# New instruction orders on all engines at the layer crossing and at the end, with eleven copies moved to ScalarE and six low parts to GpSimd

**Trace summary.** One profiled execution on the slowest core, in us unless ns is written; L12 is line 12 of the kernel. 1 busy time (PEld: TensorE's weight loads), 2 busy tenths in 40 slices (PEclk: granted clock), 3 DMA queues, 4 the chain that ended last, 5 costly groups with the idle time before them and its releaser, 6 DMA issues.

```text
span 556.1 us, 11903 instructions
## 1 busy us (share of the span) xinstructions
PE 513.3 (92%) x4206; PEld 440.6 (79%) x4206; DVE 465.6 (84%) x988; ACT 291.8 (52%) x558; POOL 171.4 (31%) x304
## 2 busy tenths in 40 slices
PE   3779898999999999999999888898999999999987
PEld 2568787898989989989889676667798888878776
DVE  3799899998888988898899989799889898968454
ACT  4767445355455545554675636662645464544522
POOL 3766633345335343344344112121111112010010
PEclk9799999999999999999999988899999999999999
DMA  8920200000000000000134110000000000000000
GB/s 278 368 82 2 76 1 1 1 2 1 2 0 0 0 0 0 0 0 0 58 87 124 58 48 1 2 2 1 11 11 2 12 1 11 2 11 2 11 11 10
DMA packets 17069, 17.92 MB, mean 32 GB/s; under 512 B 2816, under 2 KB 14208, under 8 KB 17024
## 3 DMA queue, kind: packets, MB, share of 16 engines
q1 hardware_dynamic: 16592, 16.74, 9.6%
q10 hardware_dynamic: 432, 0.59, 0.3%
HBM read 16.27 MB, written 1.05 MB: 31 GB/s over the span
## 4 chain that ended last, share of the span: by engine, by line
PE 70%; DVE 16%; issue 6%; POOL 3%; ACT 2%; DMA 1%; SPq 0%; DVEq 0%; POOLq 0%; ACTq 0%
PE bank L1914 13%; PE bank L1920 12%; PE bank L1915 11%; PE bank L1916 11%; PE bank L2017 5%; PE bank L1995 4%; PE bank L1984 4%; PE bank L2204 3%; PE bank L2187 2%; PE bank L2052 2%; PE bank L2174 2%; DMA W1raw<-in_Wv 1%; POOL rs L468 1%; DVE Mx L1402 1%; DVE ss L1224 1%
## 5 line engine op out<-in xcount | busy, mean ns | idle before, releaser
L468 POOL TENSOR_TENSOR rs<-rs,neg_half 128x4 f32<-128x4 f32 x64 | 66.1, 1033 | 5.0
L797 ACT ACTIVATE V<-bank 128x512 f32<-128x512 f32 x64 | 38.5, 602 | 33.1 <-PE bank L2187 33.1
L435 POOL TENSOR_TENSOR var<-mv,eps 128x1 f32<-128x1 f32 x32 | 6.7, 209 | 156.5 <-DVE mv L1456 101.5
L1402 DVE TENSOR_REDUCE Mx<-bank 128x4 f32<-128x512 f32 x64 | 43.8, 688 | 9.5 <-PE bank L2174 9.4
L1914 PE MATMUL bank<-W1h,xfT 128*128 128x352 f32 (+1 forms) x128 | 47.1, 368 | 3.6 <-issue 1.2
L478 POOL TENSOR_TENSOR Pr<-Pr,rinv 128x512 f32<-128x512 f32 x32 | 34.1, 1067 | 52.1 <-DVE rinv L1271 52.0
L1914 PE MATMUL bank<-W1h,xaT 128*128 128x512 f32 (+1 forms) x80 | 33.8, 422 | 9.6 <-DVE Qs L1251 5.3
L1916 PE MATMUL bank<-W1h,xfT 128*128 128x352 f32 (+1 forms) x128 | 41.4, 323 | 0.0
L1915 PE MATMUL bank<-W1l,xfT 128*128 128x352 f32 (+1 forms) x128 | 41.4, 323 | 0.0
L466 POOL TENSOR_TENSOR rs<-ss,p_eps 128x4 f32<-128x4 f32 x64 | 15.0, 235 | 78.3 <-DVE ss L1224 66.1
L1914 PE MATMUL bank<-Woh,OTh 128*128 128x256 f32 x128 | 37.3, 291 | 0.0
(11 more groups left out here) (216 smaller groups left out, 1652.2 us busy)
## 6 DMA issues: line engine op xcount, KB each, us to landing
W1raw<-in_Wq SPq DMA_DIRECT2D x9, 256.0 KB, 5.3
Woraw<-in_Wo SPq DMA_DIRECT2D x4, 512.0 KB
W1raw<-in_e_gate SPq DMA_DIRECT2D x8, 176.0 KB, 2.7
W1raw<-in_e_up SPq DMA_DIRECT2D x8, 176.0 KB, 3.0
stage<-in_WuT SPq DMA_DIRECT2D x1, 1024.0 KB
stage<-in_WgT SPq DMA_DIRECT2D x1, 1024.0 KB
stage<-in_WdT SPq DMA_DIRECT2D x1, 1024.0 KB
out_x<-X SPq DMA_DIRECT2D x8, 128.0 KB, 1.7
```

What stands on the lines that cost most here:

```text
L468: e.tensor_tensor(rs[:, cols], rs[:, cols], neg_half[:, cols], ALU.pow).then_inc(rs_done, 1)
L797: e.activation(E2[:, j % 4, :], sa_bank[:, :], ACT.Exp, scale=float(D1) ** -0.5)\
L1402: e.tensor_reduce(Mx[:, a:a + HG * (HG - 1) + 1:HG], scored[:, :] .rearrange("p (h k) -> p h k", h=HG), AX.X, ALU.max).then_inc(smax_done, 1)
```

**Old kernel.**

| what | value |
|---|---|
| median of three runs | 557.08 us (556.9 to 558.43) |
| the profiled execution's own time | 558.15 us |
| its span | 556.1 us |
| TensorE (PE) matmul busy | 513.3 us, 92% |
| VectorE (DVE) busy | 465.6 us, 84% |
| ScalarE (ACT) busy | 291.8 us, 52% |
| GpSimd (POOL) busy | 171.4 us, 31% |
| chain that ended last, by engine | PE 70%, DVE 16%, issue 6%, POOL 3%, ACT 2%, DMA 1% |

**Reference program.**

```python
x = x + tanh(g_xattn[0]) * L0_xattn(layernorm(x), ctx, Wq, Wk, Wv, Wo, gq, gk)
x = x + tanh(g_ffn[0])   * L0_ffn(layernorm(x), W_up, W_gate, W_down)
x = x + tanh(g_xattn[1]) * L1_xattn(layernorm(x), ctx, pos, pos, Wq, Wkv, Wout, bout)
x = x + tanh(g_ffn[1])   * L1_ffn(layernorm(x), gate_w, w_gate, w_up, w_down)

def L0_xattn(h, ctx, Wq, Wk, Wv, Wo, gq, gk):      # 16 heads of 128
    q, k, v = h @ Wq, ctx @ Wk, ctx @ Wv           # split into heads
    q, k = rmsnorm(q, gq), rmsnorm(k, gk)          # per head
    return (softmax(q @ k.T / sqrt(128)) @ v) @ Wo

def L0_ffn(x, W_up, W_gate, W_down):               # weights made ternary first
    return (silu(x @ wu.T) * (x @ wg.T)) @ wd.T

def L1_xattn(h, ctx, pos, cpos, Wq, Wkv, Wout, bout):   # 32 heads of 8
    q, (k, v) = h @ Wq, split(ctx @ Wkv)
    q, k = rope(q, pos), rope(k, cpos)
    return (softmax(q @ k.T / sqrt(8)) @ v) @ Wout + bout

def L1_ffn(x, gate_w, w_gate, w_up, w_down):       # 8 experts of 176, top 2 of softmax
    h = silu(x @ w_gate[e]) * (x @ w_up[e])        # for every expert e
    return sum_e(w_te[:, e] * (h @ w_down[e]))
```

**Modification.** The lists `last_batch` and `between_layers`, with the first step of layer 1, become one list `crossing` on each engine; the last two steps of layer 1 become one list `closing`. The calls of `opening`, `layer0_step` and `layer1_step` are put in new orders on every engine as well; the loop still runs sequences 3 to 6, and the layer-1 step is now written out for 2 to 6. In `opening` the eight copies of the transposed weights of sequences 0 and 1 (`save_pt`) go from VectorE to ScalarE; in `crossing` the copies `t1q_save(0)`, `t1q_save(1)` and `t2_save(0)` do so too. The low parts 1 to 6 of the layer-1 weights (`split_lo`) go from VectorE to GpSimd and are counted by a semaphore of their own; part 0 stays on VectorE. `c_save` and the first `move_v` get a wait more. No arithmetic is added or removed. The diff, cut to its core:

```diff
-        def batches(e, opening, step, last_batch):
+        def batches(e, opening, step):
 
             opening()
             with e.Fori(3, B - 1) as i:
                 step(i)
-            last_batch(B - 1)
-
-        def steps(e, step, last_step):
-
-            for i in range(1, B):
-                step(i, i + 1 < B, i + 2 < B, i + 3 < B)
-            last_step(B)
+
+        def steps(step):
+
+            for i in range(2, B - 1):
+                step(i, i + 2 < B, i + 3 < B)
 
...
+            def split_lo(b, at, n):
+
+                if is_step(b, at):
+                    e.wait_ge(stage_hi, 2 * TERN + n + 1)
+                    hi, lo, src = layer1_chunk(n)
+                    e.tensor_tensor(lo, src, hi.bitcast(F32), ALU.subtract).then_inc(split_done, 1)
...
+            def crossing():
+                rms_q(7, 0)
+                rms_k(7, 0)
+                normalise(6, 3)
+                rms_q(7, 1)
+                rms_k(7, 1)
                 ln_c(0)
-                normalise(i - 1, 3)
-                rms_q(i, 1)
-                rms_k(i, 1)
-                normalise(i, 0)
-                rms_q(i, 2)
-                rms_k(i, 2)
-                ln_f(i - 1)
-                normalise(i, 1)
-                rms_q(i, 3)
-                rms_k(i, 3)
-                normalise(i, 2)
-
-            batches(e, opening, layer0_step, last_batch)
-
-            def between_layers(i):
+                normalise(7, 0)
+                rms_q(7, 2)
+                rms_k(7, 2)
+                ln_f(6)
+                normalise(7, 1)
+                rms_q(7, 3)
+                rms_k(7, 3)
+                ln_c(1)
                 ready_layer1()
-                ln_c(1)
-                normalise(i - 1, 3)
-                ln_f(i - 1)
+                normalise(7, 2)
+                normalise(7, 3)
+                ln_f(7)
                 ln_c(2)
+                split_lo(8, 8, 1)
                 ln_c(3)
+                split_lo(8, 8, 2)
+                split_lo(1, 1, 3)
                 add_bias(0)
                 add_bias(1)
                 add_bias(2)
                 add_bias(3)
                 ln_d(0)
-
-            between_layers(B)
-
-            def layer1_step(i, nxt, frt, far):
+                weights(0)
+                ln_c(4)
+                split_lo(1, 1, 4)
+                split_lo(1, 1, 5)
+                split_lo(1, 1, 6)
+                ln_d(1)
+                add_bias(4)
+
...
             def c_save(b):
 
                 e.wait_ge(qkv_done, b + 1)
+                wait_ge(e, va_done, 2 * (b - 1))
                 e.activation(qk[:, 0:D], m1[:, D:2 * D], ACT.Copy)
...
+            def t1q_save(b):
+                e.wait_ge(t1_done, b + 1)
+                wait_ge(e, sc_done, SG * b)
+                e.activation(QT1.rearrange("p t q -> p (t q)"), m1[:, :].bitcast(F16), ACT.Copy).then_inc(t1q_saved, 1)
+
+            def t2_save(b):
+                e.wait_ge(t2_done, b + 1)
+                wait_ge(e, st_done, SG * b)
+                e.activation(QT2.rearrange("p t q -> p (t q)"), m2[:, :].bitcast(F16), ACT.Copy).then_inc(t2_saved, 1)
+
+            def save_pt(b, g):
+                e.wait_ge(pt_done, GROUPS * b + g + 1)
+                wait_ge(e, o_done, GROUPS * b + g)
+                e.activation(PT[:, :], tq_bank[:, :], ACT.Copy).then_inc(pt_saved, 1)
+
...
+            def crossing():
                 lnc_stats(0)
-                sum_q(i, 0)
-                shift_scores(i - 1, 3)
-                sum_k(i, 0)
-                scale_q(i, 0)
-                row_sums(i - 1, 3)
-                scale_k(i, 0)
+                sum_q(7, 0)
+                shift_scores(6, 3)
+                sum_k(7, 0)
+                scale_q(7, 0)
+                row_sums(6, 3)
+                out_lo(6, 2)
+                scale_k(7, 0)
                 angles()
-                act_up(i - 2, 1)
-                sum_q(i, 1)
-                out_lo(i - 1, 2)
-                save_pt(i - 1, 3)
-                times_gate(i - 2, 1)
-                scale_q(i, 1)
-                sum_k(i, 1)
-                hidden_lo(i - 2, 0)
-                shift_scores(i, 0)
-                scale_k(i, 1)
+                sum_q(7, 1)
+                act_up(5, 1)
+                sum_k(7, 1)
+                times_gate(5, 1)
+                scale_q(7, 1)
+                save_pt(6, 3)
+                hidden_lo(5, 0)
+                scale_k(7, 1)
+                shift_scores(7, 0)
+                sine_tables()
+                row_sums(7, 0)
+                split_lo(7, 7, 0)
+                out_lo(6, 3)
+                sum_q(7, 2)
                 c_norm(0)
-                row_sums(i, 0)
-                sine_tables()
-                sum_q(i, 2)
-                sum_k(i, 2)
-                out_lo(i - 1, 3)
-                save_pt(i, 0)
-                shift_scores(i, 1)
-                scale_q(i, 2)
-                hidden_lo(i - 2, 1)
-                scale_k(i, 2)
-                attn_residual(i - 1)
-                row_sums(i, 1)
-                out_lo(i, 0)
-                ffn_norm(i - 1)
-                sum_q(i, 3)
-                sum_k(i, 3)
-                ffn_residual(i - 2)
-                save_pt(i, 1)
-                ffn_in_lo(i - 1)
-                shift_scores(i, 2)
-                scale_q(i, 3)
-                scale_k(i, 3)
+                sum_k(7, 2)
+                hidden_lo(5, 1)
+                shift_scores(7, 1)
+                save_pt(7, 0)
+                scale_q(7, 2)
+                attn_residual(6)
+                scale_k(7, 2)
+                row_sums(7, 1)
+                lnc_stats(1)
+                ffn_residual(5)
+                sum_q(7, 3)
+                ffn_norm(6)
+                sum_k(7, 3)
+                save_pt(7, 1)
+                scale_q(7, 3)
+                ffn_in_lo(6)
+                out_lo(7, 0)
+                scale_k(7, 3)
                 ctx_lo(0)
-                row_sums(i, 2)
                 c_inputs(0)
-                split_lo(i, B - 1, 0)
-                act_up(i - 1, 0)
-                out_lo(i, 1)
-                times_gate(i - 1, 0)
-                save_pt(i, 2)
-
-            batches(e, opening, layer0_step, last_batch)
-
-            def between_layers(i):
-                lnc_stats(1)
+                shift_scores(7, 2)
+                out_lo(7, 1)
                 rope(0)
                 rope_sum(0)
-                shift_scores(i - 1, 3)
+                act_up(6, 0)
+                row_sums(7, 2)
+                times_gate(6, 0)
                 stack_los(0)
+                shift_scores(7, 3)
+                save_pt(7, 2)
+                row_sums(7, 3)
                 c_norm(1)
-                row_sums(i - 1, 3)
-                hidden_lo(i - 2, 0)
-                t1q_save(0)
-                out_lo(i - 1, 2)
-                save_pt(i - 1, 3)
-                act_up(i - 2, 1)
                 ctx_lo(1)
-                times_gate(i - 2, 1)
+                out_lo(7, 2)
+                save_pt(7, 3)
                 c_inputs(1)
-                out_lo(i - 1, 3)
-                hidden_lo(i - 2, 1)
+                act_up(6, 1)
+                hidden_lo(6, 0)
+                out_lo(7, 3)
+                times_gate(6, 1)
                 max_group(0, 0)
+                rope(1)
                 max_group(0, 1)
                 max_group(0, 2)
-                rope(1)
+                rope_sum(1)
                 max_group(0, 3)
-                rope_sum(1)
-                attn_residual(i - 1)
-                lnc_stats(2)
-                stack_los(1)
                 max_group(0, 4)
                 max_group(0, 5)
+                stack_los(1)
...
                 if is_step(b, 0):
-                    e.wait_ge(stage_lo, 2 + c)
+                    e.wait_ge(split_done, 1 + c)
...
                 if is_step(b, 0) and c == 0:
-                    e.wait_ge(stage_lo, L1_CHUNKS)
+                    e.wait_ge(split_done, L1_CHUNKS - 1)
...
             def layer0_step(i):
                 project_q(i, 0)
                 project_k(i, 0)
                 project_v(i, 0)
+                values(i - 1, 2)
                 scores(i - 1, 3)
-                values(i - 1, 2)
                 up(i - 2, 1)
+                project_q(i, 1)
                 gate(i - 2, 1)
-                project_q(i, 1)
                 turn_q(i, 0)
                 turn_k(i, 0)
                 project_k(i, 1)
+                out_project(i - 1, 1)
                 project_v(i, 1)
                 turn_p(i - 1, 3)
+                turn_hidden(i - 2, 0)
                 scores(i, 0)
+                values(i - 1, 3)
                 project_v(i, 2)
-                out_project(i - 1, 1)
-                values(i - 1, 3)
-                turn_hidden(i - 2, 0)
+                project_q(i, 2)
                 turn_q(i, 1)
-                project_q(i, 2)
+                turn_k(i, 1)
```

(253 more changed lines are left out.)

1024 lines of the change are left out of this document (493 added, 531 removed).

**Outcome.** Run time went up by 1.8%.

The changed kernel takes 568.27 us (median of four runs, 565.87 to 570.95) against 557.75 us before (four runs), a ratio of 1.0184 with a 95% interval of 1.0151 to 1.0216: 10.5 us slower. The forecast was 551 us.

What follows compares the result with a forecast made beforehand. TensorE was taken to set the time in the steady layers, with VectorE holding it up in opening and crossing. Gains of 2, 4 and 0.5 us, 6.5 in sum, less 0.5 for queued copies, gave 551 us, between 545 and 558.5.

Steps and rivals of the forecast that it cites:

- have room even if GpSimd is twice as slow for a low part: Receiving engines: ScalarE busy 45.20 of 83 us in the opening, GpSimd 25.7 of 112 us in the crossing.
- the term of 4 us won in the crossing: Crossing, 278 to 390 us: about 11.7 us taken off VectorE gives TensorE about 4 us, partly through a steadier clock.
- the loops gave nothing to win: Steady layers: TensorE's matmuls fill all 42.00 us of a layer-0 stretch, so new loop orders have nothing to fill.
- strongest way to a slower kernel: Reordered loops make TensorE wait for VectorE: 10 us lost against 6 won, 561 us; slower by over 0.3% had chance 0.17.
- The layer-1 part: Layer-1 loop, in the way to a slower kernel: TensorE waits 0.8 us more in each of five steps.
- The layer-0 part: Layer-0 loop, in the way to a slower kernel: TensorE waits 1.5 us more in each of four steps.
- the opening: From 28 to 111 us: eight copies, 5.5 us, leave VectorE, and about 2 us of that reaches TensorE.
- the end: Last 55.1 us, TensorE idle 6.9 us: no work moves, only the order changes; about 0.5 us won.
- The clock: Crossing: granted clock sinks to 0.88 for 42 us; at full clock its 36.15 us of matmuls take some 4 us less.

**Why the prediction was wrong.**

**The main cause: moving the six low parts to GpSimd shut VectorE out while they ran.** With the six low parts put back on VectorE and all else of the change kept, the kernel took 557.5 us instead of 568.3. With only the six moved to GpSimd in the kernel before, it took 571.4 us instead of 558.2, though part of that is another matter: there TensorE also waited 5.0 us because short GpSimd additions stood behind a low part in GpSimd's list. VectorE instructions that read two tensors from SBUF, and the layer normalisation (a `tensor_scalar` from SBUF to SBUF), don't advance while a GpSimd low part of 3.2 to 3.6 us runs: the rotary product took 3.44 us instead of 0.42, the cosine product 3.32 instead of 0.68, the rotary sum 3.25 instead of 0.69, the layer normalisation 3.01 instead of 0.41. Each ended 0.1 to 0.6 us after the end of a low part: the held instruction still had to run, the longer ones of 512 columns behind it by the most. Over the nine lengthened instructions of the crossing the excess is 15.3 us (some of it beside the bias additions that follow on GpSimd), against the 9.7 us of work that had been taken off. VectorE lost by the relief. TensorE then waited 6.4 us in one piece for a result behind the stretched instructions, and 2.5 us for the stretched normalisation.

**It is shut out for the length of an instruction, it doesn't share a rate.** With each low part cut into eight GpSimd instructions at the same place the same work took GpSimd longer (28.5 us instead of 19.7), yet the longest of those VectorE instructions was 0.96 us, and the kernel took 555.8 us, 12.5 us less. The Trainium skill says this on the page "SBUF — State Buffer", section "Who interferes with whom": VectorE and GpSimd share one pair of SBUF ports, an instruction takes it whole, a VectorE instruction with two SBUF inputs contends with a GpSimd one that reads SBUF, and so does `tensor_scalar` in a mode that uses both ports. The traces agree: sums and products of two SBUF operands and the SBUF-only `tensor_scalar` were held, and those that took one operand from PSUM kept their 0.68 us. Instructions that read a single tensor from SBUF and only reduce it were not held either: the statistics kept their 0.43 us and the row sums their 0.69 beside GpSimd low parts. In which mode the normalisation ran, no trace here shows. The kernel before shows the lock in both directions in its first 21 us, VectorE's timeline and then GpSimd's:

```profile
17.37 1.22 DVE L1120 TENSOR_TENSOR W1l<-W1raw,W1h 128x1024 fp32r<-128x1024 f32 x1
...
19.48 0.43 DVE L1148 BATCH_NORM_STATS2 stats<-X 128x6 f32<-128x256 f32 x1 [0.29 <-DMA X<-in_x]
...
17.95 2.87 POOL L445 TENSOR_TENSOR W1l<-W1raw,W1h 128x1024 fp32r<-128x1024 f32 x1
```

The GpSimd low part that started while VectorE was forming one of its own took 2.87 us instead of the 2.38 us of its like below, so there it was GpSimd that waited.

**The step of the prediction that failed** was the judgement that ScalarE and GpSimd "have room even if GpSimd is twice as slow for a low part", and with it the term of 4 us won in the crossing. Both facts were right: GpSimd had 25.7 us of work in 112, and a low part does take it twice as long (3.2 against 1.6 us). Room on the receiving engine was the wrong question. The right one was what VectorE does beside it. The term of 4 us won was 11.9 us lost between the layer-0 result of sequence 4 and the expert input of sequence 1. Of these 10.2 us came back with the low parts on VectorE. The 1.7 us that stayed lost belong to the new order and the three copies, which had been taken to gain. The trace of before held the warning. GpSimd already formed low parts in its opening, and there the normalisation on VectorE took 1.85 us instead of about 0.41; in four of the layer-1 steps the normalisation of the experts' input took 0.81 us beside a bias addition of 0.73 us on GpSimd. VectorE's timeline of the kernel before:

```profile
27.21 0.69 DVE L1256 TENSOR_TENSOR Ks<-bank,rs 128x512 f32<-128x512 f32 x1
27.82 1.85 DVE L1156 TENSOR_SCALAR xn<-X,mv,rstd 128x256 f32<-128x256 f32 x1
```

GpSimd's timeline of the kernel before:

```profile
27.14 2.38 POOL L445 TENSOR_TENSOR W1l<-W1raw,W1h 128x1024 fp32r<-128x1024 f32 x1
```

The part ends at 29.52 and the normalisation at 29.67 us, while the instruction before it, which reads PSUM, is untouched.

**The second loss was priced in the prediction but not forecast.** It held that the loops gave nothing to win, and named as its strongest way to a slower kernel 1.5 us more in each layer-0 step and 0.8 us in each of the five layer-1 steps. The layer-1 part happened at that size: the step went from 25.2 to 26.0 us, with one wait of TensorE of 0.7 us in each, and with the old step orders put back the kernel took 563.9 us, 4.4 us less. The layer-0 part did not: the step went from 36.4 to 36.2 us. A loop in which TensorE waits for next to nothing (1.0 us from 390 to 510 us before) is not safe from reordering; there was no gain left in it, but there was a loss. One call moved back alone (the output projection of the attention) only shifted the wait to another operand and left the step at 26.1 us, so which pair of calls does it is open.

**What was right, and what was luck.** The rest of the change works. With low parts and layer-1 steps both undone the kernel took 552.2 us, 6.0 us less than the kernel before beside it (558.2). That 6 us had been forecast for the whole change is a coincidence, for two parts of the change were undone here and the gains lie elsewhere than expected. In the profiled executions the opening won 5.7 us, where 2 us had been expected; the layer-0 steps won 1.2 us, where nothing had; the crossing lost 1.2 us, where 4 us less had been expected; the end won 0.6 us, where 0.5 had. In the changed kernel itself TensorE idles 5.6 us of the 83 us of the opening instead of 8.7, so idle time in that stretch explains 3.1 of the 5.8 us by which its first layer-0 result comes earlier. How much of the gain is due to the eight copies on ScalarE and how much to the new order was not tried apart.

**The clock** was taken to get steadier, and with the whole change it did not. From 320 to 362 us its mean was 0.84 instead of 0.88, and from 376 to 390 us 0.76 instead of 1.00. This is the changed kernel:

```profile
362.00:376.00 14.00, 9.19 (x113) 7.03 (x111) 13.35 (x22) 5.45 (x15) 10.97 (x10) 1.00 0.01 2
376.00:390.00 14.00, 10.64 (x78) 8.99 (x79) 11.33 (x29) 5.26 (x11) 1.09 (x1) 0.76 0.00 0
```

In the second case it fell behind a stall: from 369 to 376 us TensorE had been busy for only 2.19 us, at 1.00 (2.4 GHz), and from 376 to 383 us the mean was 0.51, nearly all of it at the lower level of 1.2 GHz. So part of what that stall cost was paid after it. The 0.84 can't be put down to the held instructions alone: with the low parts in eighths the clock from 320 to 362 us was 0.84 as well, with TensorE busy for 37.33 of the 42 us. With both losses undone it was 1.00 in both stretches from 320 us on and 0.96 in the one ahead of them.

**What to carry to other kernels.**

Before work goes from VectorE to GpSimd, list what VectorE runs at that time. If those are instructions with two tensor operands in SBUF, or a `tensor_scalar` from SBUF to SBUF, the move costs VectorE up to one whole GpSimd instruction for each; place the GpSimd work beside VectorE instructions that read PSUM, or cut it into pieces shorter than what VectorE can afford to wait. Look also at what stands behind the moved work in GpSimd's list and who waits for it: in the kernel before with only the low parts moved, that alone made TensorE wait 5.0 us. An instruction's longest duration against its median in the trace before (1.85 against 0.41 us here) shows such a clash already.

When a change has several parts, price each by itself: here one part gave 6 us, one took 4.4 and one took 11.

**What the runs showed that was not expected.**

Cutting a 1,408-column GpSimd subtraction into eight raised its own cost from 3.2 to about 5.1 us (15.3 us for three) and lowered the kernel's time by 12.5 us. It came out no worse than VectorE doing the work itself (555.8 and 557.5 us; the intervals of their ratios to the kernel before, 0.9927 to 0.9978 and 0.9972 to 1.0038, just meet), though GpSimd's total for the six parts rose from 19.7 to 28.5 us.

Moving the low parts cost 13.2 us in the old orders and 10.8 us in the new ones, more than the excess time of the stretched VectorE instructions less the work taken off (15.3 - 9.7 = 5.6 us in the new orders, about nothing in the old ones). In the old orders 5.0 us of TensorE's waiting came from the bias additions that stood behind a low part in GpSimd's list. The rest is likely the place of the stalls, on instructions that TensorE was waiting for, and the lower clock behind some of them; the runs do not split it.
